# A new order of every engine's work in a four-engine token loop

## The diff under test

The bodies of TensorE, ScalarE, VectorE and GpSimd are put into a new order, and the jobs of the four shared banks are dealt out anew. The fourth transpose of attention weights (`attend(it, 3)`) now comes ahead of the sums over 64 tokens (`window`). The statistics, variance, power and scaled mean of the first norm are computed at the end of the round in which the block's tokens are made (events `B...`), where they stood in the following round (events `C...`); the normalising itself (`gated_rows`) stands near the start of ScalarE's next round, in two halves. Sending of rows comes earlier on VectorE, right after the third mask. The wait on the routing product (`Crs`) goes from `opened` to `windowed`. Splitting of the experts' weights near the loop's end is placed anew: ScalarE's first half a round earlier. No arithmetic is added or removed. In the diff, runs of removed lines in the bodies are cut, as the old order stands above.

```diff
@@ -623,11 +623,11 @@
-JOBS = ("VV0 AV1 AR0 Epos BX01 AR1 Ctr01 Ctr23 Cp01 Cp23 AV2 BX23 AV4 AV3 Cwin0 Cwin1 Cwin2 Cwin3").split()
-bank_of = {job: i % 4 for i, job in enumerate(j for j in JOBS if j != "VV0")}
-bank_of["VV0"] = bank_of["AV1"]
-bank_of["Cwin3"] = bank_of["Cwin0"]
-orders = [" ".join(j for j in JOBS if bank_of[j] == i) for i in range(4)]
+orders = ["BX01 Ctr23 BX23 Cwin2",
+          "AR0 Cp01 AR1 AV4",
+          "Epos Cp23 Cwin0 VV0 AV1 AV2",
+          "Ctr01 AV3 Cwin1 Cwin3"]
+bank_of = {job: i for i in range(4) for job in orders[i].split()}
@@ -639,14 +639,14 @@
-ln1_step = sig("ln1_step", "Cst1 Cag1 Cve1 Cms1")
+ln1_step = sig("ln1_step", "Bst1 Bag1 Bve1 Bms1")
...
-root = sig("root", "Drs2 Crs1")
-gate_step = sig("gate_step", "Cdot Crs Cg1 Cg")
+root = sig("root", "Drs2 Brs1")
+gate_step = sig("gate_step", "Cdot Cg1 Cg Crs")
@@ -830,8 +830,6 @@
     def values(it, j):
...
-        if j <= 1:
-            band_ready.wait(eng, it.before(), "Nbl")
@@ -898,56 +896,55 @@
     def body(it):
         a, b, c, e = (it.runs(s) for s in "ABCE")
         if b:
+            x_turned(it, 0)
             logits(it, 0)
...
             logits(it, 1)
         if a:
             queries(it, 0)
...
         if e:
             positions(it)
...
         if c:
             gated_turned(it, 0)
+        if b:
+            logits(it, 2)
+        if c:
             gated_turned(it, 2)
         if b:
...
+            logits(it, 3)
+            attend(it, 0)
         if c:
             gate_product(it, 0)
             gate_product(it, 2)
...
+        if b:
+            attend(it, 1)
+            weigh(it, 0)
         if a:
             values(it, 3)
+        if b:
+            attend(it, 2)
+            x_turned(it, 2)
+            weigh(it, 1)
+            attend(it, 3)
+        if a:
+            queries(it, 1)
+        if b:
+            weigh(it, 2)
         if c:
             window(it, 0)
             window(it, 1)
             window(it, 2)
         if b:
...
+            weigh(it, 3)
+        if a:
+            values(it, 4)
+        if it.runs("V"):
+            values(it, 0)
+        if a:
+            values(it, 1)
         if c:
             window(it, 3)
...
+        if a:
+            values(it, 2)
     iterations_until(eng, body, NB + 1)
@@ -1002,14 +999,14 @@
-    def gated_rows(it):
-        ln1_step.wait(eng, it, "Cms1")
-        wx_ready.wait(eng, it.before(), "Cwx3")
-        for k in range(KT):
+    def gated_rows(it, k0):
+        if k0 == 0:
+            ln1_step.wait(eng, it.before(), "Bms1")
+            wx_ready.wait(eng, it.before(), "Cwx3")
+        for k in (k0, k0 + 1):
...
-            if k % 2:
-                last.then_inc(xn1_ready.sem, 1)
+        last.then_inc(xn1_ready.sem, 1)
@@ -1075,73 +1072,74 @@
     def body(it):
...
+        n, a, b, c, d = (it.runs(s) for s in "NABCD")
+        if b:
+            x_taken(it, 0)
+        if c:
+            gated_rows(it, 0)
+            gated_rows(it, 2)
+        if a:
+            query_taken(it, 0)
+        if b:
+            expo(it, 0)
+        if c:
+            gated_taken(it, 0)
+            gated_taken(it, 2)
+        if b:
+            expo(it, 1)
+            take_at(it, 0)
+            expo(it, 2)
+        if c:
+            projected(it, 0)
+            projected(it, 2)
+        if b:
+            take_at(it, 1)
+            expo(it, 3)
+        if c:
+            gates_taken(it)
+        if b:
+            take_at(it, 2)
+            x_taken(it, 2)
+        if c:
+            gated_upper(it, 0)
+            gated_upper(it, 1)
+        if a:
+            value_taken(it, 3)
+        if c:
+            gated_upper(it, 2)
+            gated_upper(it, 3)
         if it.off == NB:
...
+            for x in range(E // 2, E):
                 upper_parts(eng, x)
+        if a:
+            query_taken(it, 1)
+        if b:
+            take_at(it, 3)
+        if n:
+            main_rows(it)
         if a:
             x_biased(it)
         if n:
...
+            band_upper(it)
+        if a:
+            value_taken(it, 4)
         if it.runs("V"):
             value_taken(it, 0)
         if a:
             value_taken(it, 1)
...
+        if d:
+            scaled(it)
+        if it.off == NB + 1:
+            leave(eng, 1)
+        if d:
+            fallen(it)
         if a:
             value_taken(it, 2)
...
+        if it.off == NB - 1:
+            eng.wait_ge(w_experts, 16 * 2 * CC)
+            s_full[1].wait(eng, it, "BS3")
+            for x in range(E // 2):
                 upper_parts(eng, x)
...
     iterations(eng, body)
@@ -1202,7 +1200,9 @@
     def statistics(it, n):
-        blk = it.block("C" if n == 0 else "C")
+        if n == 0:
+            t_ready.wait(eng, it, "Bt3")
+        blk = it.block("BC"[n])
@@ -1210,7 +1210,7 @@
     def aggregates(it, n):
...
-            alone(eng, (ln.sem, ln.count(it, "Cst1")))
+            alone(eng, (ln.sem, ln.count(it, "Bst1")))
@@ -1219,14 +1219,15 @@
     def variance(it, n):
...
-            ln1_step.wait(eng, it, "Cag1")
+            ln1_step.wait(eng, it, "Bag1")
+            xn1_ready.wait(eng, it, "Cxn23")
...
     def mean_scaled(it):
-        root.wait(eng, it, "Crs1")
+        root.wait(eng, it, "Brs1")
@@ -1301,6 +1302,7 @@
+        gate_step.wait(eng, it, "Crs")
@@ -1328,7 +1330,6 @@
     def opened(it):
...
-        gate_step.wait(eng, it, "Crs")
@@ -1402,100 +1403,102 @@
     def body(it):
...
+        n, a, b, c, d, e = (it.runs(s) for s in "NABCDE")
         if b:
             mask(it, 0)
         if d:
             aggregates(it, 1)
...
+        if b:
+            mask(it, 1)
         if d:
             variance(it, 1)
...
+        if e:
+            placed(it)
         if a:
             query_part(it, 0)
...
+        if b:
+            mask(it, 2)
+        if e:
             sending(it)
         if it.off == NB:
             whole_tiles(eng)
         if b:
+            sum_turned(it, 0)
+            sum_turned(it, 1)
+        if d:
+            best_of(it)
+        if it.off == NB:
+            for x in range(E // 2):
+                lower_parts(eng, x)
+        if b:
+            mask(it, 3)
+        if c:
+            dots(it, 0)
+            dots(it, 2)
+        if b:
             tokens(it, 0)
...
+        x_seen_blocks(it)
+        if c:
+            opened(it)
+        if d:
+            mean_scaled2(it)
+        if it.off == NB + 1:
+            for x in range(E // 2, E // 2 + 2):
+                lower_parts(eng, x)
+        if c:
+            closed(it)
+        if d:
+            choices(it)
+        if b:
+            tokens(it, 1)
+        if c:
+            gated_part(it, 0)
+        if b:
+            sum_turned(it, 2)
+            sum_turned(it, 3)
+        if c:
+            routed_part(it)
+            gated_part(it, 1)
+            gated_part(it, 2)
+            gated_part(it, 3)
+        if b:
+            tokens(it, 2)
+        if a:
+            query_part(it, 1)
+        if c:
+            gates_turned(it, 0)
+            gates_turned(it, 1)
+            windowed(it, 0)
+            windowed(it, 1)
+        if b:
+            tokens(it, 3)
+        if c:
+            gates_turned(it, 2)
+        if b:
+            statistics(it, 0)
+        if c:
+            gates_turned(it, 3)
+        if b:
+            aggregates(it, 0)
+        if c:
+            windowed(it, 2)
+        if b:
+            variance(it, 0)
+        if n:
+            band_lower(it)
+        if c:
+            windowed(it, 3)
+        if b:
+            mean_scaled(it)
         if d:
             spreads(it)
         if it.off == NB + 1:
             leave(eng, 1)
...
+            for x in range(E // 2 + 2, E):
                 lower_parts(eng, x)
...
         if c:
...
             taken[bank_of["Cwin3"]].wait(eng, it, "Cwin3")
             statistics(it, 1)
...
         if image_of(it, 4):
             channel_variance(eng, image_of(it, 4))
         if image_of(it, 3):
@@ -1525,7 +1528,7 @@
     def power(it, n):
...
-        ln.wait(eng, it, ("Cve1", "Dve2")[n])
+        ln.wait(eng, it, ("Bve1", "Dve2")[n])
@@ -1576,15 +1579,13 @@
     def body(it):
...
+        n, b, d, s = (it.runs(x) for x in "NBDS")
         if it.off == NB + 1:
             leave(eng, 1)
+        if d:
+            power(it, 1)
         if n:
             halo_rows(it)
...
         for i in range(2):
             at_ = it.off + 4 - i
             if at_ % IB == 0 and 0 < at_ // IB < NI:
@@ -1593,6 +1594,8 @@
+        if b:
+            power(it, 0)
```

More of the change, by code:

```diff
@@ L908, in body @@
                     queries(it, 0)
-                if b:
-                    attend(it, 0)
                 if e:
                     positions(it)
+                if c:
+                    gated_turned(it, 0)
                 if b:
-                    x_turned(it, 0)
                     logits(it, 2)
+                if c:
+                    gated_turned(it, 2)
+                if b:
+                    logits(it, 3)
```

(98 more changed lines are left out.)

## The program it belongs to

```python
# layer 0
x = x + conv_attn(_gn(x))            # image norm, Wq/Wk/Wv/Wo, softmax over the 9 neighbours
# layer 1
t = _to_tokens(x)
xn = _ln_t(t)                        # "first norm": mean and variance over 256 channels
g = sigmoid(tanh(xn @ Wp.T + bp) @ Wg.T)
t = t + windowed_sum(g * xn, 64) / windowed_sum(g, 64)
u = _ln_t(t)                         # "second norm"
p = softmax(u @ router_w.T); the two best experts of each token, their weights made to sum to 1
t = t + u + sum(weight[e] * (gelu(u @ w1[e] + b1[e]) @ w2[e] + b2[e]) for both experts e)
x = _from_tokens(t)
```

## Where the time went without the edit

| | |
|---|---|
| time before, median of 3 | 1345.53 us (1344.19 to 1347.63) |
| the profiled execution | 1347.45 us, span of its trace 1345.7 us |
| PE busy in the span | 1178.5 us (88%) |
| DVE busy | 1129.6 us (84%) |
| ACT busy | 1019.0 us (76%) |
| POOL busy | 735.9 us (55%) |
| mean granted clock of TensorE | 0.964 of full speed |

### Its profile

One profiled execution on the slowest core, in us unless ns is written; L12 is line 12 of the kernel. 1 busy time (PEld: TensorE's weight loads), 2 busy tenths in 40 slices (PEclk: granted clock), 3 DMA queues, 4 the chain that ended last, 5 costly groups with the idle time before them and its releaser, 6 DMA issues. The chain is left out here.

```text
span 1345.7 us, 28681 instructions
## 1 busy us (share of the span) xinstructions
PE 1178.5 (88%) x7937; PEld 1051.8 (78%) x7937; DVE 1129.6 (84%) x4241; ACT 1019.0 (76%) x2186; POOL 735.9 (55%) x964
## 2 busy tenths in 40 slices
PE   4699988999989899899999645999999999999973
PEld 3588777878778788778788534999999999999962
DVE  6478897988888888788888786899999999999972
ACT  1687877887878788788887654888888888888842
POOL 2114665656556666566666553566655555556560
PEclk9999999999999999999999867999999999999985
DMA  8524353636344222222211148777899999999988
GB/s 285 190 89 135 89 163 84 156 96 158 94 133 122 74 83 77 80 69 88 73 46 61 41 158 304 243 255 247 258 332 350 343 350 339 347 345 340 349 263 294
DMA packets 132523, 255.78 MB, mean 190 GB/s; under 512 B 41488, under 2 KB 54800, under 8 KB 132112
## 3 DMA queue, kind: packets, MB, share of 16 engines
q1 hardware_dynamic: 97744, 165.57, 38.9%
q0 software_dynamic: 25920, 71.60, 15.6%
q10 hardware_dynamic: 8704, 16.78, 3.2%
HBM read 120.27 MB, written 100.68 MB: 164 GB/s over the span
## 5 line engine op out<-in xcount | busy, mean ns | idle before, releaser
L1830 POOL DMA_INDIRECT answers<-yy,dest_i x284 | 285.4, 1005 | 205.7 <-DVE yy L1983 121.8
L1553 POOL DMA_INDIRECT sent<-tn,slot_s x256 | 264.2, 1032 | 134.8 <-issue 74.4
L1881 PE MATMUL s_bank<-band,hh 128*128 x568 | 165.1, 291 | 0.8 <-issue 0.8
L818 PE MATMUL o_bank<-vv,at 128*128 128x256 f32 x512 | 135.2, 386 | 31.2 <-DVE tt L1271 30.6
L1931 ACT ACTIVATE hid<-m_bank,b_all 128x512 f32<-128x512 f32 x142 | 97.4, 686 | 82.6 <-PE m_bank L1864 82.5
L1881 PE MATMUL s_bank<-band,hl 128*128 x568 | 159.1, 280 | 0.0
L1881 PE MATMUL s_bank<-w_s,hh 128*128 x568 | 158.9, 280 | 0.0
L1965 ACT ACTIVATE zz<-xin 128x256 f32<-128x256 f32 x284 | 147.6, 600 | 10.2 <-ACT tn L1951 10.2
L1529 POOL TENSOR_TENSOR rs<-ve,halves 128x4 f32<-128x4 f32 x64 | 64.9, 1019 | 151.5 <-DVE ve L1226 151.5
L786 PE MATMUL m_bank<-wvo,band 128*128 128x258 f32 x792 | 130.5, 301 | 19.1 <-DVE band L1378 10.9
L786 PEld LDWEIGHTS m_bank<-wvo,band 128*128 128x128 f32 x792 | 107.3, 192 | 24.8 <-issue 18.5
(11 more groups left out here) (256 smaller groups left out, 3355.2 us busy)
## 6 DMA issues: line engine op xcount, KB each, us to landing
xin<-sent SPq DMA_DIRECT2D x71, 524.0 KB, 5.4
got<-answers SPq DMA_DIRECT2D x64, 512.0 KB, 6.2
w1hs<-rT SPq DMA_DIRECT2D x71, 256.0 KB, 3.8
w1ls<-w_s SPq DMA_DIRECT2D x71, 256.0 KB, 5.0
xs<-in_x SPq DMA_DIRECT2D x32, 512.0 KB, 9.1
raw<-in_x SPq DMA_DIRECT2D x32, 512.0 KB
out_x<-tn ACTq DMA_DIRECT2D x32, 512.0 KB
answers<-yy,dest_i POOLq DMA_INDIRECT x284
```

Of the source, the lines that this page charges most:

```text
L818: last = eng.matmul(o_bank[:, 0:C], at[:, k % 2, j, :], vv[:, value_slot(it.block("B"), k + j), 0:C], start=(j == 0), stop=(j == 1))
L1553: eng.indirect_dma_start(sent, bass.IndirectOffsetOnAxis(slot_s[:, par, j, k:k + 1], 0), tn[:, par, k, :], None).then_inc(scattered[par], 16)
L1830: eng.indirect_dma_start(answers, bass.IndirectOffsetOnAxis(dest_i[:, at_ % RING, k:k + 1], 0), yy[:, slot, k, :], None).then_inc(rows_out ...
L1881: last = eng.matmul(y_bank[half][:, k * C:(k + 1) * C], hx[:, par, f, ts], rhs, start=(n == 0), stop=(n == 3 * CC - 1))
```

## A guess before measuring

The prediction took TensorE to set the token loop's pace, with VectorE a second limit: 1345.5 - 30 (waits) - 6 (loop's end) = 1309.5, say 1311 us, 8 times in 10 between 1282 and 1346.

## Timing with the edit

Change in run time: -2.7%.

The changed kernel takes 1309.85 us (median of 8 runs, 1307.87 to 1311.44) where the kernel before takes 1346.44 us (median of 8, 1344.19 to 1348.89). The ratio is 0.9728, with a 95% interval of 0.9716 to 0.9739: 36.6 us less. The span of the profiled execution is 1307.4 us, before 1345.7.

A forecast was written before the change was run, and what follows sets the result against it.

The forecast's parts named there:

- what sets the pace in the token loop: Token loop: TensorE busy 523.2 of 580 us, 56.8 idle; the change can only remove waits, no arithmetic.
- three waits: TensorE's waits for tokens, first softmax and first norm's rows, 49.1 us in the stretch, go by half, saving 30 us.
- the weighted sums: TensorE's weighted sums of attention stand further apart in the new order, one reason given for shorter waits; no own size.
- VectorE as the second limit: VectorE's own work, 19.1 us a round, with a loaded round's end, becomes a second limit near 20.5 to 21.5 us.
- the third wait: TensorE's wait for the first norm's rows, 8.5 us in the stretch, to go by half like the other two.
- The way to the other side: VectorE's lumped tail delays next masks and normalising: 0.6 us more wait a round, 1365 us; slower given 0.19.
- The loop's end: Last rounds: statistics a round earlier and part of the weight splitting out of that chain give back about 6 us.

## Review

### Why the prediction came out near, and where its steps missed

The main cause of the gain is that TensorE no longer stands still in each round for two results of other engines: the second tile of tokens, which VectorE made too late to free the one attention output bank, and the first tile's softmax, which ScalarE had not finished when TensorE reached its transpose. They cost 23.9 and 16.7 of PE's 56.8 idle us in the 580 us from 110 to 690 of the trace before, and both are absent from the trace after. In the kernel before, making that second tile of tokens earlier gave 1330.63 us, and moving that first transpose later as well (with ScalarE's copy of it behind the second softmax) gave 1311.19; the whole change gives 1309.85. In the changed kernel, the first transpose put back to its old place alone gave 1386.70 us, with a wait of 55.0 us in the same stretch. The second tile's place was not put back in the changed kernel.

**What bounds the kernel.** The prediction took TensorE as what sets the pace in the token loop, and the removal of its waits as the gain. This held. A round, taken from the first to the 27th placing of rows by TensorE, fell by 1.44 us, from 22.59 to 21.15. PE's idle time in a round fell from 2.21 us (56.8 / 580 x 22.59) to 1.20 (32.8 / 580 x 21.15). The remaining 0.43 us is PE's busy time, 20.38 to 19.95 us a round, by the trace's modelled ends. It is not from those two moves: with them alone the idle time fell to 0.98 us a round and the busy time stayed at 20.35. About half of it lies in the logits, whose busy time is 3.74 us a round after the change and 3.94 before and with the two moves alone; two of their groups now stand back to back. What gives the rest stays open.

**How much of the waits goes.** The prediction let three waits (tokens, softmax, normalised rows; 49.1 us in the stretch) go by half, for 30 us over 32 rounds, which is 24 in 26. That step was mis-sized, and its split was wrong: two waits went whole, the third stayed (8.5 to 9.6 us), the wait for a value's bank grew from 7.1 to 15.0 us, and the masks added 5.0. The 26 rounds gave 37.5 us.

One reason that it gave for these waits was wrong as well: the weighted sums do not stand further apart. In the first of these rows TensorE starts the second weighted sum of a round, in the last the third, which needs the one attention output bank again; between them VectorE makes the second tile of tokens. First before the change, then after:

```profile
396.67 1.03 PE L818 MATMUL o_bank<-vv,at 128*128 128x256 f32 x4
...
402.10 0.48 DVE L1271 SCALAR_TENSOR_TENSOR tt<-o_bank,rden,xt 128x256 f32<-128x256 f32 x1
...
402.73 1.10 PE L818 MATMUL o_bank<-vv,at 128*128 128x256 f32 x4 [0.96 <-DVE tt L1271]
```

```profile
423.69 1.10 PE L818 MATMUL o_bank<-vv,at 128*128 128x256 f32 x4
...
425.69 0.48 DVE L1272 SCALAR_TENSOR_TENSOR tt<-o_bank,rden,xt 128x256 f32<-128x256 f32 x1
...
426.31 1.10 PE L818 MATMUL o_bank<-vv,at 128*128 128x256 f32 x4
```

The two sums now start 2.6 us apart, where it was 6.1, and there is no wait, because VectorE makes the tile 2.0 us behind the start of the second sum and not 5.4. Before, the splitting of the next band stood ahead of that tile on VectorE; now it stands at the end of the round.

**VectorE as the second limit.** The prediction halved the waits because it expected VectorE's own work to bound the round at 20.5 to 21.5 us. The round came out at 21.15, but the reason did not hold. VectorE works 519.98 of 580 us, or 19.0 a round, and stands idle in each for something else, as its and ScalarE's largest waits after the change show (from 110 to 690 us: us in total, times, longest):

```profile
ACT xn L1007 <- DVE mean_rs L1232: 27.0, 28, 2.6
DVE std L1231 <- POOL rs L1532: 25.2, 28, 2.8
```

VectorE waits 0.9 us a round for GpSimd's power of the first norm, and ScalarE opens its round by waiting for what follows from it. In one round the timeline of GpSimd shows why:

```profile
411.34 2.25 POOL L1556 DMA_INDIRECT sent<-tn,slot_s  x1 [0.30 <-issue]
413.61 1.05 POOL L1532 TENSOR_TENSOR rs<-ve,halves 128x4 f32<-128x4 f32 x1
```

The variance was there at 411.3 (VectorE's row starts at 411.14 and takes 0.16), but GpSimd was still sending rows, and began the power 2.3 us later. So the normalised rows stay late. That this kept the third wait from falling is argued from these rows; the power in another place was not tried. The way to the other side that the prediction named, late masks and late normalising through VectorE's full end of the round, is there, but small: TensorE's waits for the two are 14.6 us in the stretch after and 8.5 before, 0.2 us more a round, where it had 0.6.

**The loop's end.** The prediction gave the last rounds 6 us for statistics made a round earlier and for weight splits taken out of the last block's chain. They gave nothing: it took 93.1 us from the 27th placing of rows to the experts' first matmul, before and after. This was the step that failed outright. The last block's chain itself did become shorter. VectorE's scaled mean of its second norm starts 88.5 us behind the 27th placing before the change (791.50 - 703.02) and 84.2 after it (751.47 - 667.28); these 4.3 us are what the three rounds behind that placing give at 1.44 us each. What took them back is the sign to leave the loop, which the prediction did not look at. VectorE used to give it right behind that mean, and now gives it behind two more pairs of subtractions (its part of the weight splits) and the choice of experts. SyncE, which loads the experts' tokens, waits for this sign:

```profile
SPq L1762 <- DVEq L355: 10.5, 1, 10.5
```

L355 is the line of the sign. The scaled mean and the load, before and then after:

```profile
791.50 0.16 DVE L1236 SCALAR_TENSOR_TENSOR mean_rs<-mv,rs 128x4 f32<-128x4 f32 x1
...
792.69 2.63 SPq L1787 DMA_DIRECT2D xin<-sent  x3
```

```profile
751.47 0.16 DVE L1237 SCALAR_TENSOR_TENSOR mean_rs<-mv,rs 128x4 f32<-128x4 f32 x1
...
755.92 2.78 SPq L1790 DMA_DIRECT2D xin<-sent  x3
```

The load starts 4.5 us behind the mean where it was 1.2, and the first matmul 4.5 us behind the load where it was 3.5. With VectorE's first four pairs of subtractions and the signs to leave put back where they stood before the change, the mean starts 84.0 us behind the 27th placing, the load 1.1 us later and the first matmul 3.5 us after that: 88.7 us in all, and the kernel took 1305.89 us. The place of the subtractions shows no such effect: four pairs now stand ahead of the last block's dot products for the gate, and ScalarE waits 7.29 us for those (2.46 with the pairs put back), but the last block's second norm came no earlier with them put back.

**The sum.** 1311 us was forecast and 1309.85 measured. The nearness is luck, as two errors nearly cancel: the 26 rounds gave 13 us more than the 24 forecast for them, and the other six rounds with the loop's end, which were to give some 12, lost 1.8 us ahead of the first placing. The experts gave 2.5 us, which the prediction did not have.

**The rest of the change nets out.** Apart from the two moves, the new order makes the round 0.18 us shorter (21.15 against 21.33 with the two moves alone), 4.8 us in 26 rounds, and gives it back at both ends: the first placing comes 3.9 us later (117.47 against 113.55) and the last rounds take 1.3 us more (93.1 against 91.8). The parts by which the change is described are not its main source. With the fourth transpose behind the 64-token sums again the kernel took 1317.24 us, 7 us of the gain. With the first norm's statistics in the round that uses them it took 1497.33 us: the normalising now stands near the head of ScalarE's round and has to find them ready, and TensorE waits 5.1 us a round for its rows. The kernel before, which normalised late in the round, waited 0.3 us.

The Trainium skill ("Perfetto Trace Analysis", section "Optimization Strategy") advises to look for the gaps of the engine that one optimises, to find what they wait for, and to make that start sooner. The traces here agree: the second tile of tokens, moved ahead on VectorE, took out a wait of 23.9 us in 580 and gave 15 us of the whole. The other move goes the opposite way, as the step that waits is put later: the first transpose, moved back on TensorE, took out a wait of 17.6 us and gave 19.

### What to carry to other kernels

In a loop of engines that each issue in order, list the waits of the pacing engine for one round and move first the instruction on the other engine that ends the largest of them; then look for what ends next, since another chain can end close behind it: here the first move gained only half of the wait that it took out. A step that is moved to the head of an in-order queue needs its inputs a round earlier, or it stops all that stands behind it. At a loop's end, follow the chain of the last block through every engine up to the sign on which the next stage starts: work that looks like filler stands in the way when the sign comes behind it.

### What the hardware showed

A long wait of TensorE costs more than its own length. With the first norm's statistics put back into the round that uses them (1497.33 us), PE stood idle for 5.10 us, and in the 7 us that hold the end of this wait and the matmuls after it the granted clock was 0.51, the lower of its two levels (1.2 GHz); then it was back at 1.00 (2.4 GHz). The windows of that run:

```profile
427.00:433.00 6.00, 2.65 (x22) 2.10 (x20) 5.26 (x29) 1.01 (x4) 1.72 (x2) 1.00 0.33 95
433.00:440.00 7.00, 5.24 (x25) 5.24 (x26) 2.86 (x20) 4.96 (x12) 3.73 (x12) 0.51 0.00 0
440.00:446.00 6.00, 6.00 (x44) 5.65 (x44) 5.04 (x30) 4.03 (x13) 4.48 (x6) 1.00 0.29 92
```

Its timeline shows the price: a group of six logit matmuls took 1.63 us there, where the same group takes 0.96 at full clock in the changed kernel.

```profile
434.76 1.12 PE L828 MATMUL m_bank<-ident,xn 128*128 128x128 f32 x4 [5.10 <-ACT xn L1007]
435.53 1.63 PE L786 MATMUL s_bank<-band,rT 128*128 128x256 f32 x6
```

```profile
418.01 0.96 PE L786 MATMUL s_bank<-band,rT 128*128 128x256 f32 x6
```

A round of that run is 6.1 us longer than in the changed kernel. PE's idle time is 5.48 us a round instead of 1.20, and its busy time 21.79 instead of 19.95; the logits alone take 4.94 us a round instead of 3.74. In the kernel before, with two waits of up to 1.1 us in each round, the clock was 0.99 in the stretch from 110 to 690 us; with the first transpose put back in the changed kernel, one wait of up to 2.4 us in each round, it was 0.94. The Trainium skill ("TensorE: Matmul & The Clock Gate", section "What's actually happening") has a gate that halves the array's clock by how busy it has been; the level of 0.51 agrees.
